# Layer-0 experts: 96 slots each, packed into blocks of 128 rows, with column tiles of 32 tokens as the stationary side

**Trace summary.** How to read it: one execution, slowest core, us unless ns; L and a number is a source line. 1 busy time by engine, 2 the same in 40 slices (tenths; PEclk the granted TensorE clock), 3 DMA queues, 4 the chain that set the end, 5 groups by cost and what they waited for, 6 DMA issues and landing times. The chain is left out here.

```text
span 321.8 us, 5190 instructions; the slowest of 8 cores (319.0 to 321.8 us)
## 1 busy us (share of the span) xinstructions
PE 289.0 (90%) x1938; PEld 234.3 (73%) x1938; DVE 140.5 (44%) x374; ACT 129.4 (40%) x346; POOL 3.4 (1%) x14
## 2 busy tenths in 40 slices
PE   7898999999979854999999999999944997999993
PEld 7755766776658744999998998999844774656683
DVE  1334555465536792112621353225123288880231
ACT  1547556655648822332232211112020677522230
POOL 0000000000000000000000000000002000000000
PEclk9999999999999995899999999999996999999999
DMA  7999998000000042257789787437863815000000
GB/s 155 278 292 301 336 331 277 8 0 3 0 2 1 1 171 67 98 198 224 262 244 298 225 267 257 157 142 252 300 211 119 290 20 114 0 2 2 0 0 16
DMA packets 13650, 47.63 MB, mean 148 GB/s; under 512 B 1320, under 2 KB 6712, under 8 KB 12344
## 3 DMA queue, kind: packets, MB, share of 16 engines
q1 hardware_dynamic: 13192, 45.99, 44.8%
q10 hardware_dynamic: 432, 1.28, 1.7%
HBM read 47.10 MB, written 0.17 MB: 147 GB/s over the span
## 5 line engine op out<-in xcount | busy, mean ns | idle before, releaser
L999 PE MATMUL banks<-t_kv,t_raw 128*128 128x128 f32 x512 | 65.2, 282 | 7.6 <-PEq L2069 7.6
L999 PEld LDWEIGHTS banks<-t_kv,t_raw 128*128 128x128 f32 x512 | 63.0, 198 | 10.5 <-issue 9.6
L1056 DVE TENSOR_TENSOR t_x_g<-t_x_r,banks 128x256 f32<-128x256 f32 x32 | 13.5, 421 | 69.1 <-ACT t_x_r L1044 69.0
L1044 ACT ACTIVATE t_x_r<-banks 128x256 f32<-128x256 f32 x32 | 12.3, 383 | 73.2 <-PE banks L999 73.2
L1011 PE MATMUL banks<-t_raw,t_x_g 128*128 128x256 f32 x128 | 33.0, 381 | 0.1
L85 PE MATMUL banks<-t_ones 128*128 128x128 f32 x136 | 20.1, 312 | 10.1 <-PEq L2069 7.6
L85 PEld LDWEIGHTS banks<-t_ones 128*128 128x128 f32 x136 | 19.1, 225 | 10.8 <-issue 7.7
L559 ACT ACTIVATE t_probs<-banks,t_nb 128x256 f32<-128x256 f32 (+1 forms) x64 | 25.9, 424 | 0.0
L1011 PEld LDWEIGHTS banks<-t_raw,t_x_g 128*128 128x128 f32 x128 | 21.9, 191 | 2.1 <-DVE t_x_g L1056 0.5
L493 PE MATMUL banks<-t_hn_t,t_weights 128*128 128x256 f32 x64 | 16.6, 381 | 1.2 <-DVE t_pt_b L596 1.2
L501 PE MATMUL banks<-t_weights,t_o 128*128 128x256 f32 x64 | 16.6, 381 | 0.0
(11 more groups left out here) (304 smaller groups left out, 474.7 us busy)
## 6 DMA issues: line engine op xcount, KB each, us to landing
t_raw<-in_x_w SPq DMA_DIRECT2D x32, 768.0 KB, 5.7
t_raw<-in_x_w SPq DMA_DIRECT2D x7, 1088.0 KB, 6.8
t_weights<-in_wq_tiles SPq DMA_DIRECT2D x4, 512.0 KB, 13.7
t_weights<-in_wo_tiles SPq DMA_DIRECT2D x4, 512.0 KB, 13.5
t_in_raw<-in_in_w SPq DMA_DIRECT2D x1, 1344.0 KB, 7.1
t_in_raw<-in_in_w SPq DMA_DIRECT2D x1, 1160.0 KB, 15.0
t_x_raw<-in_x_w SPq DMA_DIRECT2D x1, 1088.0 KB, 10.3
t_s_delta<-in_delta SPq DMA_DIRECT2D x1, 1024.0 KB, 7.0
```

The lines of the kernel that those rows point to most:

```text
L999: mm = self.nc.tensor.matmul(self.ps_uv[s % 2][:, (i * JS0 + j) * CAP:(i * JS0 + j + 1) * CAP], raw[:, first:first + P], self.buf["x"][:, ...
L1044: self.nc.scalar.activation(self.buf["r"][:, s % 2], self.ps_uv[s % 2][:, 0:JS0 * CAP], ACT.Relu).then_inc(self.relued, 1)
L1056: self.nc.vector.tensor_tensor(self.buf["g"][:, s % 2], self.buf["r"][:, s % 2], self.ps_uv[s % 2][:, JS0 * CAP:], ALU.mult).then_inc(self ...
```

**Starting point.**

| What | Value |
|---|---|
| median of 3 runs | 324.11 us (324.01 to 324.5) |
| profiled execution | 323.95 us, span of its slowest core 321.8 us |
| spans of the 8 cores | 319.0 to 321.8 us |
| granted TensorE clock | 0.973 to 0.979 |
| busy share TensorE / VectorE / ScalarE | 90% / 44% / 40% |
| first up matmul to last up matmul of the stage (starts) | 125.0 to 231.4 us |
| last scatter matmul ends | 235.65 us |
| TensorE idle in front of up matmuls, whole stage | 7.6 us, all of it in front of the first |
| 22 weight loads issued within the stage | 132.7 to 201.7 us, median landing 5.5 us |

**Reference program.**

```python
E, F, TOPK = (8, 1024, 2)          # hidden size 256
probs = softmax(t @ gate_w)
topw, topi = top_k(probs, TOPK)    # weights normalised to sum 1, spread into combine[T, E]
up = einsum('th,ehf->etf', t, w1)
gated = relu(up) * einsum('th,ehf->etf', t, w3)
down = einsum('etf,efh->eth', gated, w2)
out = einsum('eth,te->th', down, combine)
```

**Modification.** An expert owns 96 slots, so the 8 lists take 768 rows, which are 6 blocks of 128 rows. The work is cut into 24 units (2 groups of 4 experts, 4 quarters, 3 blocks). In a unit the stationary side is a column tile of 32 tokens, four tiles next to each other in the array, and the weights are what moves, each tile with the weights of its own expert; up is two rounds over the four tiles, down is two more. The up result therefore has tokens on the partitions, so the gated product is transposed by TensorE and copied by ScalarE before the down product, which comes two steps behind. The scan of the mixer is laid out on fewer steps, its second half beginning 6 steps behind the first. Where a list is longer than 96 the whole stage is run again, for up to two more turns.

```diff
-CAP = P
+CAP = 96
+SLOTS = X0 * CAP
+BLOCKS = SLOTS // P
...
+    NU = SLOTS // CAP * NQ0 * CAP // P
+    RAW = 10
+    GE = 4
+    NB = GE * CAP // P
+    NTILE = P // Q1
+    NL = BLOCKS // 2
+    STEPS = NU + 4
...
+    @classmethod
+    def unit(cls, v):
+
+        g, rest = divmod(v, NQ0 * cls.NB)
+        return (g,) + divmod(rest, cls.NB)
+
+    @classmethod
+    def chunk(cls, v, tile):
+
+        g, q, r = cls.unit(v)
+        return (g * NQ0 + q) * cls.GE + (r * cls.NTILE + tile) // (CAP // Q1)
...
-    def sp(self, sp, steps):
+    def sp(self, sp, turn, steps):
         for s in steps:
-
-            wait_after(sp, self.d_made, s - self.RAW + 1)
-            sp.dma_start(self.raw(s), self.io["x0_w"][s]).then_inc(self.ld[s % self.RAW], 16)
+            before = s - self.RAW
+            if before >= 0:
+
+                sp.wait_ge(self.d_made, before // self.NS * self.NU + self.last_unit(before % self.NS) + 1)
+            sp.dma_start(self.raw(s), self.io["x0_w"][s % self.NS]).then_inc(self.ld[s % self.RAW], 16)
...
-                mm = nc.tensor.matmul(bank, part[:, t, c * P:(c + 1) * P],
+                mm = nc.tensor.matmul(bank[:, 0:self.GE * CAP], part[:, t, c * P:(c + 1) * P],
...
-    def pe_up(self, pe, s):
-        e, raw = s // NQ0, self.raw(s)
-        self.loaded(pe, s)
-        if s % (NQ0 * self.GE) == 0:
-
-            pe.wait_ge(self.x_taken, (s // (NQ0 * self.GE) + 1) * KH)
-
-        wait_after(pe, self.g_made, s - 1)
-        for i in range(2):
-            for j in range(JS0):
-                for c in range(KH):
-                    first = (i * KH + c) * FS0 + j * P
-                    mm = self.nc.tensor.matmul(self.ps_uv[s % 2][:, (i * JS0 + j) * CAP:(i * JS0 + j + 1) * CAP], raw[:, first:first + P],
-                                               self.buf["x"][:, c, e], start=c == 0, stop=c == KH - 1)
+    def pe_up(self, pe, turn, v):
+        u, (g, q, r) = turn * self.NU + v, self.unit(v)
+        chunks = [turn * self.NS + self.chunk(v, tile) for tile in range(self.NTILE)]
+        for s in range(chunks[0], chunks[-1] + 1):
+            self.loaded(pe, s)
+        if q == 0 and r == 0:
+
+            pe.wait_ge(self.x_taken, (2 * turn + g + 1) * KH)
+
+        wait_after(pe, self.g_made, u - 1)
+        for c in range(KH):
+            for tile, s in enumerate(chunks):
+                rows, first = slice(tile * Q1, (tile + 1) * Q1), (g * self.NB + r) * P + tile * Q1
+                mm = self.nc.tensor.matmul(self.ps_uv[u % 2][rows, :], self.buf["x"][:, c, first:first + Q1], self.raw(s)[:, c * 2 * FS0:(c + 1) * 2 * FS0],
+                                           start=c == 0, stop=c == KH - 1, tile_position=(0, tile * Q1))
         mm.then_inc(self.uv_made, 1)
 
-    def pe_down(self, pe, s):
-        b, (e, q) = self.buf, divmod(s, NQ0)
-        pe.wait_ge(self.g_made, s + 1)
+    def pe_turn(self, pe, turn, v):
+
+        u = turn * self.NU + v
+        pe.wait_ge(self.g_made, u + 1)
+
+        wait_after(pe, self.gt_copied, u)
+        for j in range(JS0):
+            mm = self.nc.tensor.transpose(self.ps_gt[:, j * P:(j + 1) * P], self.buf["g"][:, u % 2, j * P:(j + 1) * P],
+                                          self.k["ident"])
+        mm.then_inc(self.g_turned, 1)
+
+    def pe_down(self, pe, turn, v):
+        u, (g, q, r) = turn * self.NU + v, self.unit(v)
+        pe.wait_ge(self.gt_copied, u + 1)
         if q == 0:
 
-            pe.wait_ge(self.x_taken, 2 * KH)
-            wait_after(pe, self.ys_los, e - 1)
+            pe.wait_ge(self.x_taken, 2 * (turn + 1) * KH)
+            wait_after(pe, self.ys_los, turn * BLOCKS + (g - 1) * self.NB + (2 if r == 0 else r + 1))
         for j in range(JS0):
-            mm = self.nc.tensor.matmul(self.ps_ye[e % 2][:, 0:H], b["g"][:, s % 2, j * CAP:(j + 1) * CAP],
-                                       self.raw(s)[:, UV0 + j * H:UV0 + (j + 1) * H], start=q == 0 and j == 0, stop=q == NQ0 - 1 and j == JS0 - 1)
+            for tile in range(self.NTILE):
+                rows, raw = slice(tile * Q1, (tile + 1) * Q1), self.raw(turn * self.NS + self.chunk(v, tile))
+
+                mm = self.nc.tensor.matmul(self.ps_ye[r][rows, :], self.buf["g_t"][:, u % 2, j * P + tile * Q1:j * P + (tile + 1) * Q1],
+                                           raw[:, UV0 + j * H:UV0 + (j + 1) * H], start=q == 0 and j == 0 and r != 1, stop=q == NQ0 - 1 and j == JS0 - 1 and r != 0,
+                                           tile_position=(0, tile * Q1))
         mm.then_inc(self.d_made, 1)
...
+    def act_take_gt(self, act, turn, v):
+        u = turn * self.NU + v
+        act.wait_ge(self.g_turned, u + 1)
+        wait_after(act, self.d_made, u - 1)
+        self.nc.scalar.activation(self.buf["g_t"][:, u % 2], self.ps_gt, ACT.Copy).then_inc(self.gt_copied, 1)
+
+    @classmethod
+    def last_of(cls, b):
+
+        g, r = divmod(b, cls.NB)
+        return (g * NQ0 + NQ0 - 1) * cls.NB + (1 if r == 0 else r)
+
+    def act_outputs(self, act, turn, b):
+        act.wait_ge(self.ws_taken, turn + 1)
+        act.wait_ge(self.d_made, turn * self.NU + self.last_of(b) + 1)
+        wait_after(act, self.scattered, turn * BLOCKS + b - 1)
+        self.nc.scalar.activation(self.buf["ys_hi"][:, b % 2], self.ps_ye[b % self.NB], ACT.Copy, scale=self.buf["ws"][:, b:b + 1]).then_inc(self.ys_his, 1)
...
+    @classmethod
+    def finished(cls, s, behind):
+
+        return [b for b in range(BLOCKS) if cls.last_of(b) + behind == s]
+
+    def pe_step(self, pe, turn, s):
+        if s < self.NU:
+            self.pe_up(pe, turn, s)
+        if 1 <= s <= self.NU:
+            self.pe_turn(pe, turn, s - 1)
+        for b in self.finished(s, 4):
+            self.pe_scatter(pe, turn, b)
+        if 2 <= s < self.NU + 2:
+            self.pe_down(pe, turn, s - 2)
         if s == 2:
             self.pe_weights(pe)
-        if s >= 5 and (s - 5) % NQ0 == 0:
-            self.pe_scatter(pe, (s - 5) // NQ0)
...
-    PLACES = 10
+    AT = (0, 0, 1, 1, 2, 3, 3, 4, 5, 6)
+    SECOND = 6
```

More of the change, by code:

```diff
@@ L56 @@
 SMALL0 = [("ident", P), ("mask", T), ("eps", 2), ("flag", 1), ("ln1_w", KH), ("ln2_row", H), ("gw0", KH * X0), ("lower0", X0 * X0),
-          ("conv0_w", 6 * KCONV), ("conv0_b", 6), ("dt0", 2), ("d0", NE0), ("norm0_w", NE0), ("before", P), ("slots", CAP)]
+          ("conv0_w", 6 * KCONV), ("conv0_b", 6), ("dt0", 2), ("d0", NE0), ("norm0_w", NE0), ("before", P), ("slots", CAP), ("owner", BLOCKS * X0)]
 SMALL1 = [("gw1", KH * X1), ("lower1", X1 * X1), ("conv1_w", 6 * KCONV), ("conv1_b", 6), ("dt1", 2), ("d1", NE1), ("norm1_w", NE1), ("after", P),
@@ L841, in _ @@
             for n in range(KH):
-                experts.act_gathered(act, n)
+                experts.act_gathered(act, 0, n)
             for j in range(0, NE0, 2):
@@ L920 @@
 class Experts0:
+    NU = SLOTS // CAP * NQ0 * CAP // P
[5 more added lines that the diff above has]
+    STEPS = NU + 4
     NS = X0 * NQ0
-    RAW = 10
-    GE = BANK // CAP
     def __init__(self, nc, sem, name, io, banks, k, buf, ld):
         self.nc, self.io, self.k, self.buf, self.ld = nc, io, k, buf, ld
-        self.ps_uv, self.ps_ye, self.ps_y = (banks[:, 0], banks[:, 1]), (banks[:, 3], banks[:, 5]), banks[:, 4]
+        self.ps_uv, self.ps_gt, self.ps_y = (banks[:, 0], banks[:, 1]), banks[:, 2, 0:FS0], banks[:, 4]
+        self.ps_ye = (banks[:, 3, 0:H], banks[:, 3, H:2 * H], banks[:, 5, 0:H])
         self.ps_x = (banks[:, 0], banks[:, 1], banks[:, 3], banks[:, 5])
[L933 to L937, removed]
+        self.ps_ws = banks[:, 4, 0:BLOCKS * 2 * X0].rearrange("p (b n) -> p b n", b=BLOCKS)
+        self.ps_ot = (banks[:, 6], banks[:, 7])
+        (self.gathered, self.x_taken, self.ws_made, self.ws_chosen, self.ws_taken, self.ot_made, self.ot_taken, self.uv_made, self.relued, self.g_made,
+         self.g_turned, self.gt_copied, self.d_made, self.ys_his, self.ys_los, self.scattered) = (sem(f"{name}_{s}") for s in (
+            "gathered", "x_taken", "ws_made", "ws_chosen", "ws_taken", "ot_made", "ot_taken", "uv_made", "relued", "g_made",
+            "g_turned", "gt_copied", "d_made", "ys_his", "ys_los", "scattered"))
     def add_buffers(self, sb):
@@ L942, in add_buffers, with last_unit @@
             b["ys_" + part] = sb("x0_ys_" + part, [P, 2, H], F32R)
-        b["r"], b["g"] = sb("x0_r", [P, 2, JS0 * CAP]), sb("x0_g", [P, 2, JS0 * CAP])
-        b["ot"], b["ws"] = sb("x0_ot", [P, X0, T], F32R), sb("x0_ws", [P, X0])
+        b["r"], b["g"], b["g_t"] = (sb("x0_" + s, [P, 2, FS0]) for s in ("r", "g", "g_t"))
+        b["ot"], b["ws"], b["chosen"] = sb("x0_ot", [P, BLOCKS, T], F32R), sb("x0_ws", [P, BLOCKS]), sb("x0_chosen", [P, BLOCKS, X0, 2])
+    @classmethod
[7 more added lines that the diff above has]
+    @classmethod
+    def last_unit(cls, s):
+        return max(v for v in range(cls.NU) if s in [cls.chunk(v, tile) for tile in range(cls.NTILE)])
     def raw(self, s):
```

(211 more changed lines are left out.)

**Outcome.** The edit saved 2.8% of the run time.

The changed kernel takes 315.32 us (median of 4 runs, 314.67 to 315.52) against 324.31 us of the kernel before (4 runs beside them): a ratio of 0.9719, with a 95% interval from 0.9701 to 0.9737. The profiled execution's slowest core has a span of 312.5 us instead of 321.8 us.

What follows compares the result with a forecast made beforehand. The prediction took TensorE to set the pace of the expert stage, on the path that sets the end. Its terms, -8.6 - 2.4 - 1.5 + 3 + 2 = -7.5 us, gave about 316 us, range 308 to 325.

Steps and rivals of the forecast that it cites:

- Units: Expert stage on TensorE: 24 units of 3.2 us, 76 us, replace 32 chunks, 84.8 us in all; 8.6 us less.
- four tiles run at once: Up and down products: four column tiles overlap, so 16 up passes take 1.74 us and 16 down passes 0.87 us.
- The changes between tiles and the whole array: Within a unit on TensorE: all switches between whole array and column tiles together cost 0.35 us, an estimate.
- Scatter: Scatter of the expert stage: 24 matmuls instead of 32, at 0.30 us each, 2.4 us less.
- Gather and lists: Gather and lists of the expert stage: they shrink by a quarter, about 1.5 us less.
- End of the stage: Tail of the expert stage: two more scatters of four matmuls (2.4 us) behind a longer transpose-and-copy chain, 3 us more in all.
- Denser scan of the mixer: Mixer scan during the expert stage: TensorE waits for VectorE here and there, perhaps 2 us more.
- Waits for weights: Weight loads of the expert stage: some 4 chunks needed in 11 us, near what loads reach; little waiting expected.
- The way to slower: Units: tile-shape changes of 0.3 us or more each and doubled scan waits leave no saving, near 327 us; slower overall 0.20.

**Why the prediction was right.**

The forecast was 316 us, and 315.32 was measured. The main cause is the one it named: the expert stage is bound by TensorE, and 24 units of 3.09 us (74.2 us) took the place of 32 chunks of 2.65 us (84.8 us). That is 10.6 us, more than the whole gain of 9.0 us. Several terms around it were off, by up to 2 us and in both directions, so that the time came out within 1 us is partly luck.

Neither half of the change brings this alone. With 96 slots and the weights still stationary the kernel took 323.05 us, 0.9954 of before: a pass over a 128x128 weight block took 1.76 / 16 = 0.110 us with 96 moving columns and 0.111 with 128, and in other products of the kernel before 0.108 with 64 and 0.118 with 2. So in this range the time goes by the stationary block and not by what moves over it. That it is the load of the next block is read from these rows, not tested apart; a fixed 0.11 us for every pass that TensorE takes is out, as 128 passes with stationary blocks of 32 columns, on four column tiles in layer 1, take 3.87 us, 0.030 each. The Trainium skill, "TensorE: Matmul & The Clock Gate", section "LDWEIGHTS (loading the stationary operand)", says that the time of a weight load goes by the columns of the stationary operand, about P / 1.2 ns, by estimate 107 ns for 128; the 0.110 us per pass above agree.

With the column tiles and 128 slots the kernel took 341.87 us, 1.056 of before, because the tiled unit costs 3.11 us against 2.65. Only once the tokens are the stationary side does the number of passes follow the number of rows, and rows of two experts can share a block: 128 rows are 1.33 lists of 96, which cost 1.33 x 2.65 = 3.53 us before and 3.09 now.

Point by point, each term as it was forecast and as it was measured on the slowest core:

- Units, -8.6 us forecast, -10.6 measured. That four tiles run at once was right: 16 passes of 512 columns take 1.83 us up to the next group. The changes between tiles and the whole array were put at 0.35 us per unit; the unit's 3.09 us less the streams of 1.74, 0.87 and 0.21 leave 0.27, or 0.09 for each of three changes. The forecast's unit added up to 3.17 us and was rounded to 3.2, 24 of them to 76 us; 84.8 less 76 would be 8.8 and not 8.6.
- Scatter, -2.4 us forecast, about -1.0 measured: mis-sized. I divided the busy time of two interleaved groups by their count (0.30 us); from start to start a scatter matmul takes 0.12 us, and 8 fewer are 1.0 us.
- Gather and lists, -1.5 forecast, -1.5 measured: the stage begins 0.5 us earlier (124.45 against 125.0), and the transposes of lists and the weight sums take 3.1 us of TensorE instead of 4.1.
- End of the stage, from the last down group to the last scatter: +3 forecast, +1.7 measured. The forecast charged two more scatters there, 2.4 us, although the 24 matmuls of the scatter term count them already, so they stood in the sum twice. The stretch did grow by 2.7 us (1.87 to 4.56), but 1.0 of that are eight scatter matmuls that only moved there from between the units. Of the 1.7 left, 1.0 is waiting for VectorE's low halves (1.43 and 0.69 us, before once 1.13), and about 0.5 a lower clock in the last scatter: on core 2, where the clock stayed up, the stretch is 4.09 us.
- Denser scan of the mixer, +2 us of waits forecast, none measured: from 128 us to the last down group TensorE waits for nothing. This step failed. What the scan cost instead is TensorE time: the mixer's groups between the units take 14.1 us from start to start, 12.9 before, +1.3. That each of them now stands next to column tiles is the likely reason; it was not tested apart.
- Waits for weights, little forecast, none measured, although the 22 loads issued within the stage now land in 7.5 us (median) instead of 5.2 (the table's 5.5 counts seven loads of layer 1 with them).
- Not foreseen, +1.0 us: the 24 filler matmuls behind the scatter run at a lower clock, 3.86 us instead of 2.84.
- Not foreseen, -0.5 us: at the start of the stage the second up product ran at a granted clock of 0.78 before and of 1.00 now. The first two cost 2.25 us more than steady ones before, and 1.77 now.

The measured terms sum to -10.6 - 1.0 - 1.5 + 1.7 + 1.3 + 1.0 - 0.5 = -9.6 us, near the change of the span (-9.3, from 321.8 to 312.5). The forecast's terms sum to -7.5, which from 324.1 gives 316.6 rather than 316. The underestimate of the units (2.0), the scatters counted twice (1.3 net), the scan (0.7) and the clock at the start (0.5) went against the overestimate of the scatter (1.4) and the unforeseen fillers (1.0).

The way to slower that was named was 0.3 us or more for each change of tile shape, with the units saving nothing and about 327 us in all. Its price was off as well: the units save nothing already at 0.24 us per change (84.8 / 24 - 2.82 = 0.71 for three). The changes cost 0.09. The Trainium skill, "TensorEngine Tiling (Array Packing)", section "Key Properties", says that changing the tiling mode drains TensorE; the 0.09 us per change are what that can have cost in a unit at most.

No list was over 96 in these runs: no second turn shows in the trace, so what such a routing costs was not measured.

**What to carry to other kernels.**

Cutting padding pays on the side of the matmul that sets its time. Here fewer moving columns brought nothing from 128 down to 96 (0.111 and 0.110 us per pass), while 256 columns take 0.217: ask of each product whether its time goes by the moving columns, by the stationary blocks or by the blocks of rows, and read it from a row with another width. With small groups of tokens, column tiles of 32 with the weights moving let rows of several experts share a pass, at the price of a transpose and a copy per block; count whether the rows saved are more than that price (here 25% fewer blocks against 17% more per block, 3.09 us against 2.65). Count work that moves to another place once, not at both places. Time per instruction of interleaved groups is to be read from start to start, not as busy time over count.

**What the runs showed of the hardware that was not expected.**

Column tiles overlap whatever the order in which the kernel writes their passes: an up product of 16 passes took 1.94 us written tile by tile, and 1.90 to 1.92 in rounds over the four tiles. The Trainium skill, "TensorE: Matmul & The Clock Gate", section "The mechanism", says that matmuls start and end strictly in program order; by that alone the product written tile by tile would take 5.6 us by estimate (16 passes of 0.434 us, of which three overlap their neighbours). The 1.94 us don't fit this, unless the passes reach TensorE in another order than the kernel writes them, which no record shows.

At the end of the stage TensorE's clock fell, where it had not before. The windows after, on the slowest core (stretch, us, busy of TensorE, weight loads, VectorE, ScalarE and GpSimd, granted clock, DMA share, GB/s):

```profile
220.70:222.20 1.50, 0.07 (x5) 0.04 (x1) 0.58 (x2) 0.89 (x3) 0.00 (x0) 1.00 0.80 261
222.20:223.90 1.70, 1.17 (x8) 0.96 (x8) 0.67 (x2) 0.47 (x1) 0.00 (x0) 0.97 1.04 338
223.90:225.30 1.40, 1.24 (x6) 1.24 (x7) 1.05 (x4) 0.00 (x0) 0.00 (x0) 0.50 1.01 267
225.30:229.00 3.70, 3.64 (x24) 3.45 (x23) 0.69 (x1) 0.00 (x0) 0.00 (x0) 0.74 1.00 301
```

The same stretches before:

```profile
233.80:235.70 1.90, 0.79 (x6) 0.79 (x7) 0.48 (x1) 1.80 (x3) 0.00 (x0) 1.00 0.00 0
235.70:238.40 2.70, 2.63 (x24) 2.44 (x22) 1.74 (x4) 0.21 (x1) 0.00 (x0) 1.00 0.84 271
```

The third stretch after, on core 2 of the same execution:

```profile
223.90:225.30 1.40, 1.40 (x13) 1.40 (x14) 1.29 (x3) 0.00 (x0) 0.00 (x0) 1.00 0.88 236
```

On the slowest core, after two pauses (1.43 and 0.69 us), the granted clock is 0.50, the 1.2 GHz level, in the last scatter, and 0.74 on average in the fillers; before, with one pause of 1.13 us, it stayed at 1.00. The pauses alone don't decide it. All eight cores have the same two, within 0.01 us, yet on two of them (2 and 5) the clock stayed at 1.00 and the fillers took 2.84 us; on the other six they took 3.82 to 4.18. With the loops of the up product swapped, and again the same pauses, three of eight cores fell. With the column tiles and 128 slots, where the pauses (0.72 and 1.53 us) have a group of down products between them, none did. What makes the clock fall on one core and not on another stays open.
